# Macaron kernel with two attentions: the second attention projects its first batch between the last two groups of zone products, and the zone tail is dealt into its first two steps

**Profile.** The page is one execution under the profiler, slowest core; times in us unless marked ns, Lnnn a source line. Parts: engine busy times, 40 slices in busy tenths (PEclk is TensorE's granted clock), DMA queues, the critical chain, the costliest instruction groups (busy, mean ns, idle before and its releaser), DMA issues.

```text
span 1481.5 us, 27557 instructions
## 1 busy us (share of the span) xinstructions
PE 1425.8 (96%) x9728; PEld 1154.8 (78%) x9728; DVE 1102.9 (74%) x2433; ACT 977.9 (66%) x1759; POOL 595.4 (40%) x580
## 2 busy tenths in 40 slices
PE   6999999999999999999999999999989999989998
PEld 6888888765666665688888877999867777769998
DVE  3766777688888888477777787687778888866765
ACT  5556666657777777755665667877546666667886
POOL 4466667610000000026666666767501111146674
PEclk8999999999999999999999999999999999999999
DMA  6000000000000000020000002000000000000000
GB/s 180 1 1 1 1 1 1 1 0 1 2 1 1 1 1 1 2 88 1 1 0 1 1 8 79 1 2 1 1 1 2 2 2 1 2 2 1 16 15 29
DMA packets 13320, 16.87 MB, mean 11 GB/s; under 512 B 768, under 2 KB 10496, under 8 KB 12928
## 3 DMA queue, kind: packets, MB, share of 16 engines
q1 hardware_dynamic: 13184, 15.11, 3.3%
HBM read 13.01 MB, written 2.10 MB: 10 GB/s over the span
## 4 chain that ended last, share of the span: by engine, by line
PE 85%; DVE 8%; ACT 3%; issue 3%; DMA 1%; POOL 1%; SPq 0%; DVEq 0%; POOLq 0%; ACTq 0%
PE PS L646 20%; PE PS L674 10%; PE PS L1781 9%; PE PS L1798 8%; PE PS L799 5%; PE PS L819 5%; PE PS L807 4%; PE PS L170 2%; PE PS L1183 2%; PE PS L778 2%; PE PS L1187 2%; PE PS L1158 2%; PE PS L1140 1%; PE PS L1168 1%; PE PS L1207 1%
## 5 line engine op out<-in xcount | busy, mean ns | idle before, releaser
L543 POOL TENSOR_TENSOR RR<-AR,RR 128x512 fp32r<-128x512 f32 x150 | 193.9, 1292 | 470.6 <-ACT RR L574 464.3
L610 ACT ACTIVATE AR<-PS 128x512 f32<-128x512 f32 x224 | 133.9, 598 | 164.9 <-PE PS L646 162.6
L512 DVE TENSOR_TENSOR AR<-AR,PS 128x512 f32<-128x512 f32 x224 | 153.3, 685 | 116.6 <-PE PS L646 113.9
L918 ACT ACTIVATE AR<-PS 128x512 f32<-128x512 f32 x256 | 152.4, 603 | 85.9 <-PE PS L807 85.1
L995 DVE TENSOR_REDUCE AR<-PS 128x2 f32<-128x512 f32 x256 | 172.0, 684 | 21.8 <-PE PS L799 20.9
L646 PE MATMUL PS<-XHI,WG 128*128 128x512 f32 x448 | 177.1, 395 | 0.0
L646 PE MATMUL PS<-XHI,WU 128*128 128x512 f32 x448 | 174.8, 390 | 0.9 <-DVE AR L512 0.7
L516 DVE TENSOR_TENSOR AR<-AR,PS 128x512 f32<-128x512 f32 x224 | 153.8, 687 | 8.1 <-POOL RR L543 0.5
L1876 ACT ACTIVATE PS<-PS 128x1024 f32<-128x1024 f32 x96 | 96.8, 1009 | 58.9 <-PE PS L1781 58.6
L1781 PE MATMUL PS<-XHI,SL 128*128 128x256 f32 x576 | 133.6, 287 | 2.1 <-DVE XTR L1945 2.1
L2053 POOL CAST SL<-ZW 128x1024 fp32r x96 | 100.1, 1043 | 85.7 <-PE PS L1798 85.1
(11 more groups left out here) (281 smaller groups left out, 3465.4 us busy)
## 6 DMA issues: line engine op xcount, KB each, us to landing
X<-in_x SPq DMA_DIRECT2D x4, 512.0 KB, 6.6
out_x<-X SPq DMA_DIRECT2D x4, 512.0 KB, 3.2
AR<-in_w SPq DMA_DIRECT2D x1, 1792.0 KB, 11.5
XT<-in_w SPq DMA_DIRECT2D x1, 1608.0 KB, 6.5
AR<-in_zone_up SPq DMA_DIRECT2D x6, 256.0 KB, 5.3
AR<-in_zone_down SPq DMA_DIRECT2D x6, 256.0 KB, 5.6
XT<-in_sel SPq DMA_DIRECT2D x1, 896.0 KB, 6.1
SM<-in_small SPq DMA_DIRECT2D x1, 857.5 KB, 7.2
```

What stands on the lines that cost most here:

```text
L512: v.tensor_tensor(PRD[:, m % 2, :], SIL[:, m % 2, :], bank(2 + m % 2), ALU.mult).then_inc(S.prod, 1)
L543: g.tensor_tensor(HL[k % 3], GAT[:, m % 2, :], HH[k % 3].bitcast(F32), ALU.subtract).then_inc(S.h_lo, 1)
L610: act.activation(SIL[:, m % 2, :], bank(m % 2), ACT.Silu).then_inc(S.silu, 1)
L918: act.activation(PT[:, g % 2, k, 2 * jp:2 * jp + 2, :], bank(2 + m % 2).rearrange("p (j q) -> p j q", j=2), ACT.Exp, scale=SC0).then_inc(S ...
```

**Old kernel.**

- time, median of 3 runs: 1480.92 us (1480.69 to 1482.76)
- time of the profiled execution: 1483.31 us
- its span, first to last instruction: 1481.5 us
- PE busy: 1425.8 us (96%)
- DVE busy: 1102.9 us (74%)
- ACT busy: 977.9 us (66%)
- POOL busy: 595.4 us (40%)
- mean granted TensorE clock: 0.993 of full

**Reference program.**

```python
x = x + 0.5 * _L0_ffn_ref(_layernorm(x), ...)   # stage f0: experts
x = x + _L0_attn_ref(_layernorm(x), ...)        # stage a0: attention
x = x + 0.5 * _L0_ffn_ref(_layernorm(x), ...)   # stage f0 again
x = x + 0.5 * _L1_ffn_ref(_layernorm(x), ...)   # stage f1: zones
x = x + _L1_attn_ref(_layernorm(x), ...)        # stage a1: the second attention
x = x + 0.5 * _L1_ffn_ref(_layernorm(x), ...)   # stage f1 again
```

```python
c_q = h_t @ W_DQ + b_DQ
c_kv = h_t @ W_DKV + b_DKV
...
scores = jnp.einsum('bhsd,bhtd->bhst', q, k) * scale
attn = jax.nn.softmax(scores, axis=-1)
o = jnp.einsum('bhst,bhtd->bhsd', attn, v_c)
```

**Change tried.**

- TensorE: `project(0)` moves from step -2, m = 0, to a place ahead of `down(47)`, the last group of zone products, and writes banks 0 and 1. The three tail pieces behind `down(47)` move into the attention: `back(15)` to step -2, m = 3; `next_turn(14)` to step -2, m = 5; `next_turn(15)` to step -1, m = 3. The 12 filler matmuls of `keep_busy(pe, bank(0), 12)` go. The wait for the constant blocks moves from `project(0)` to `head_keys(0, 0)`, which gets a wait for `sums(15)` too.
- ScalarE: `sums(15)` moves behind the three copies of batch 0.
- VectorE: behind batch 0's `low_inputs`, `vals` and `stacks` (step -2, m = 1) come `next_copy(13)` and `stats(14)`; at m = 4 `next_normed(14)`, `add(15)`, `stats(15)`; at m = 6 `next_copy(14)`; in step -1 at m = 1 `next_normed(15)` and at m = 4 `next_copy(15)`.
- GpSimd: the constant blocks are written behind `next_power(13)`; `next_power(14)` and `next_power(15)` come behind them.

```diff
@@ a1_pool
-            g.wait_ge(N.xn, normed_before(n))
+            g.wait_ge(N.rstd, normed_before(n) - 2)
...
             g.memset(MM1, 0.0).then_inc(S.zero, 1)
+            g.wait_ge(S.zero, 1)
+            for b in (NB - 2, NB - 1):
+                next_power(g, n - 1, b)
@@ a1_pe
+        def projected(b):
+
+            return (bank(5), bank(4)) if b else (bank(0), bank(1))
...
-                    pe.wait_ge(S.blank, 7)
-                pe.matmul(bank(5)[:, 0:SEQ], WKAP2, xf_of(b), start=True, stop=True)
+                o, ov = projected(b)
+                pe.matmul(o[:, 0:SEQ], WKAP2, xf_of(b), start=True, stop=True)
...
             def head_keys(b, q):
+                if b == 0 and q == 0:
+                    pe.wait_ge(S.blank, 7)
+                    pe.wait_ge(ST[n - 1].sum, counts(n - 1).sum + NB)
...
-                    if m == 0 and far:
+                    if m == 0 and far and i > -2:
                         project(i + 2)
+                    if m == 3 and i == -2:
+                        Z.back(NB - 1)
+                    if m == 5 and i == -2:
+                        Z.next_turn(NB - 2)
+                    if m == 3 and i == -1:
+                        Z.next_turn(NB - 1)
...
+            Z = ZTAIL["pe"]
+            project(0)
+            Z.down(NZ - 1)
             for i in range(-2, NB):
                 step(i)
@@ a1_act, step
+                    if m == 0 and i == -2:
+                        ZTAIL["act"].sums(NB - 1)
@@ a1_dve, step
+                    if m == 1 and i == -2:
+                        Z.next_copy(NB - 3)
+                        Z.stats(NB - 2)
+                    if m == 4 and i == -2:
+                        Z.normed(NB - 2)
+                        Z.add(NB - 1)
+                        Z.stats(NB - 1)
+                    if m == 6 and i == -2:
+                        Z.next_copy(NB - 2)
+                    if m == 1 and i == -1:
+                        Z.normed(NB - 1)
+                    if m == 4 and i == -1:
+                        Z.next_copy(NB - 1)
@@ f1_pe, end
-            down(NZ - 1)
-            if early(n):
-                next_turn(NB - 2)
-            back(NB - 1)
-            if early(n):
-                keep_busy(pe, bank(0), 12)
-                next_turn(NB - 1)
+                ZTAIL["pe"] = names(dict(down=down, back=back, next_turn=next_turn))
+            else:
+                down(NZ - 1)
+                back(NB - 1)
```

More of the change, by code:

```diff
@@ L271, in next_normed @@
             last.then_inc(N.xn, 1)
-        TAIL, FRONT = {}, {}
+        TAIL, FRONT, ZTAIL = {}, {}, {}
         def to_zones(n):
@@ L1122, in project @@
                     pe.wait_ge(S.prep_copy, 4)
-                    pe.wait_ge(S.blank, 7)
-                pe.matmul(bank(5)[:, 0:SEQ], WKAP2, xf_of(b), start=True, stop=True)
-                pe.matmul(bank(5)[:, SEQ:2 * SEQ], T.wdqs, xf_of(b), start=True, stop=True)
+                o, ov = projected(b)
+                pe.matmul(o[:, 0:SEQ], WKAP2, xf_of(b), start=True, stop=True)
+                pe.matmul(o[:, SEQ:2 * SEQ], T.wdqs, xf_of(b), start=True, stop=True)
                 for k in range(2):
-                    last = pe.matmul(bank(4)[:, SEQ + k * 32:SEQ + (k + 1) * 32], xf_of(b)[:, k * P:(k + 1) * P], T.wckv,
+                    last = pe.matmul(ov[:, SEQ + k * 32:SEQ + (k + 1) * 32], xf_of(b)[:, k * P:(k + 1) * P], T.wckv,
                                      start=True, stop=True)
@@ L1266, in inputs @@
                 wait(act, S.kp_pe, NQ1 * b)
-                act.activation(KXH1, bank(5)[:, 0:SEQ], ACT.Identity, bias=B1K2)
+                act.activation(KXH1, projected(b)[0][:, 0:SEQ], ACT.Identity, bias=B1K2)
                 wait(act, S.qs, b)
-                act.activation(QX1, bank(5)[:, SEQ:2 * SEQ], ACT.Identity, bias=T.b1q)
+                act.activation(QX1, projected(b)[0][:, SEQ:2 * SEQ], ACT.Identity, bias=T.b1q)
             def rounded(b):
-                act.activation(QH1, bank(5)[:, SEQ:2 * SEQ], ACT.Identity, bias=T.b1q).then_inc(S.qh, 1)
+                act.activation(QH1, projected(b)[0][:, SEQ:2 * SEQ], ACT.Identity, bias=T.b1q).then_inc(S.qh, 1)
             def head_keys(b, q):
@@ L1339, in vals @@
                 wait(v, S.av, 2 * (b - 3))
[L1340 removed]
+                v.tensor_tensor(VA1[:, b % 4, :, :], projected(b)[1][:, SEQ:SEQ + 64].rearrange("p (k d) -> p k d", k=2),
                                 T.bckv.unsqueeze(1).to_broadcast([P, 2, 32]), ALU.add).then_inc(S.v, 1)
@@ L1345, in low_inputs @@
                 wait(v, S.kp_pe, NQ1 * b)
-                v.scalar_tensor_tensor(KXL1[0:64, :], bank(5)[0:64, 0:SEQ], B1K2[0:64, :], KXH1[0:64, :].bitcast(F32),
+                v.scalar_tensor_tensor(KXL1[0:64, :], projected(b)[0][0:64, 0:SEQ], B1K2[0:64, :], KXH1[0:64, :].bitcast(F32),
                                        ALU.add, ALU.subtract).then_inc(S.kl, 1)
@@ L1435, in step @@
                         early_route_dve(n + 1, m, ROUTE_A1)
+            Z = ZTAIL["dve"]
             for i in range(-2, NB):
@@ L1914, in f1_act @@
                     early_high(n, (14, 18, 24, 30).index(z) + 4)
-            sums(NB - 1)
+            if early(n):
+                ZTAIL["act"] = names(dict(sums=sums))
+            else:
+                sums(NB - 1)
         def f1_dve(n):
@@ L2014, in f1_dve, with normed @@
             if early(n):
[L2015 to L2023, removed]
+                def normed(b):
+                    next_normed(v, n, b, turned_back(b))
+                ZTAIL["dve"] = names(dict(add=add, stats=stats, next_copy=next_copy, normed=normed))
+            else:
+                add(NB - 1)
         def f1_pool(n):
@@ L2059, in f1_pool @@
             if early(n):
-                for b in range(NB - 3, NB):
-                    next_power(g, n, b)
+                next_power(g, n, NB - 3)
         PER, TILES0 = P // E0, E0 * I0 // P
```

**Effect.** New time over old: 0.9955, so close to no change.

The changed kernel takes 1474.82 us (median of 20 runs, 1472.94 to 1480.8), the kernel before, on the same chips, 1482.05 us (20 runs). The ratio is 0.9955 (95% interval 0.9949 to 0.9961): 6.7 us faster, between 5.8 and 7.6; the two medians lie 7.2 apart. Forecast were 7.3.

A forecast was written before the change was run, and what follows sets the result against it. TensorE was taken as the bound, waiting at the seam on the zone stage's tail, 13.15 us for work needing much less. 9.14 - 1.43 - 0.04 - 0.39 = 7.3 us takes the median from 1480.92 to 1473.6 us, range 1472.3 to 1474.9.

The forecast's parts named there:

- First key product: TensorE at the seam, step -2: the first key product moves from 1079.25 to 1070.11, 9.14 us earlier.
- The data's chain: From project(0)'s start through ScalarE's copies: 1.43 + 1.99 us, ready at 1069.52, ahead of TensorE's 1070.11.
- The new waits: Ahead of the first key product: sums(15) at 1069.4, deciding only if 0.7 us longer; constant blocks written beside project(0), down(47).
- The late maximum: VectorE, step -2: 2.50 us of tail work into a wait of 1.07; first maximum 1.43 us late, between 0 and 2.50.
- next_normed(15): VectorE, step -1, behind stacks(1): 0.64 us ahead of an idle 0.60, so 0.04 us given back.
- next_copy(15): VectorE, step -1, ahead of the piece at 1093.88: 0.39 us given back in full, as no idle time precedes it.
- Sum: Whole seam: 9.14 - 1.43 - 0.04 - 0.39 = 7.3 us gained, carried into the attention's full stretch.
- The rivals: Other outcomes: clock falls again 0.13, dealt work better covered 0.12, no gain to speak of 0.09, slower 0.04.
- the rival: TensorE's clock falls again in steps -2 and -1, costing 1.8 us: 1475.4 us; chance 0.13.
- The clock's reason: Six fillers in step -2 run at full clock, 1.34 us not 2.24, since the longer wait, 2.18, is gone.

The follow-up runs named there:

- deal_only: The changed kernel with project(0) behind down(47) instead of ahead of it, tail still dealt; 0.9960 of the kernel before, 5.9 us saved (4.0 to 8.0).
- no_fill: The changed kernel without the fillers of steps -2 and -1 too; 0.9961 of the kernel before, 5.8 us saved (3.9 to 7.9).
- hoist_only: The kernel before with project(0) ahead of down(47) and ScalarE's and GpSimd's part; tail and 12 fillers stay one block; 0.9987 of before, 1.9 us saved.
- twice: The changed kernel with four more VectorE instructions, results unused, ahead of next_normed(14); 0.9962 of the kernel before, 5.6 us saved (3.6 to 7.7).
- spread: The changed kernel with add(15) and stats(15) moved to step -1, batch 15's normalising, turn and copy to step 0; 0.9942 of before, 8.6 us saved.

**Why the prediction was right, and where its terms were off.**

- *First key product.* Forecast 4.20 behind `next_turn(13)`, measured 4.27; gain 9.14 forecast, 9.07 measured. Its parts, with the forecast in brackets: until TensorE is free 0.28 (0.19), projection 1.22 (1.23), last group 1.52 (1.44), six fillers 1.25 (1.34). The data's chain took 3.41 from the projection's start in deal_only (3.42), where it decided; in no_fill it was the sum.
- *The new waits.* `sums(15)` ended at 1068.37, 0.66 ahead of the first key product; I had 0.7. So the new wait is hidden by the six fillers and is the next to decide without them, as no_fill shows. The constant blocks were written from 1062.36 to 1063.39, before `project(0)` began and not beside it as forecast. A thing that the prediction did not look at is the zeroing of a tile behind them in GpSimd's list, which waits for `down(47)`; it cost nothing here and 1.35 us in hoist_only.
- *The late maximum.* 1.43 forecast; 5.21 - 3.85 = 1.36 measured, and `project(1)` 1.34 less early than the first key product. twice and spread show the term from both sides in their traces, by adding 1.28 and by taking it away.
- *`next_normed(15)`.* 0.04 forecast, nothing lost: `project(1)` 7.73 early and the key copies behind it (1082.97, answering to 1091.85 before) 7.73 too.
- *`next_copy(15)`.* This term was mis-sized: 0.39 forecast, 0.20 measured (7.73 to 7.53). The prediction read the row at 1093.88 as following on a maximum with no idle time. But from the start of that maximum (1093.16) to that row were 0.72 us, and the copy in the changed kernel starts 0.60 behind its maximum (1084.28); the copy adds 0.33 to the list (1084.88 to 1085.21), and 0.60 + 0.33 - 0.72 = 0.21 are left.
- *Sum.* 7.3 forecast, 7.53 in the trace, 6.7 (5.8 to 7.6) in the runs. The median forecast, 1473.6, was made on 1480.92, the median of three runs; over 20 runs the kernel before has 1482.05, and 7.3 less is 1474.75, beside 1474.82. So the gain was forecast well, and the time itself came out 1.2 us above the forecast because of the starting point. It lies at the very edge of the prediction's own range, 1472.3 to 1474.9. The bounds named for that range don't add up to it: a late maximum of 0.3 gives 1472.5, one of 2.5 gives 1474.7, and with fillers 0.9 later 1475.6.
- *The rivals.* The clock did not fall in either trace of the changed kernel, and waits of 1.41 and 0.41 did not do it. The rule of the Trainium skill that I set against this ("TensorE: Matmul & The Clock Gate", A second HAM failure mode: psum-queue depth-cycling) did not act in the changed kernel. In the traces of no_fill and twice the clock fell, with the fillers gone or with waits of 0.50 and 1.97 in place of none and 1.41; so the rival had more for it than I had thought. Its cost was a little too high: 4.47 is from a timeline and 2.68 from the chain, whose rows are counted otherwise. The timeline of hoist_only has 2.84 for the same instructions, so the fall cost 1.63 there and not 1.8. No step of the attention behind step 0 grew a wait, as 180.27 and 180.19 of 182.55 us show.
- *The clock's reason was not shown.* I took the full clock because the longer of the two waits ahead of the fall was gone. The clock did hold, but in hoist_only it held behind a wait of 2.31 too. That the long wait was the cause is thus not shown, and this step may have come true by another reason, or by luck.

What stays open: why the clock fell in the kernel before behind waits of 0.81 and 2.18 and held in hoist_only behind 0.80 and 2.31. One trace of each can't tell chance from cause, nor what the longer work between the waits did. The spread of the runs goes with the clock, but where it was lost in them is not known: of the 48 runs of the kernel before beside the experiments, the 8 with a mean granted clock of 0.992 or 0.993 took 1484.2 to 1486.3 us, the 10 with 0.997 or 0.998 took 1480.2 to 1482.6. The two longest of the changed kernel's 20 runs, 1480.8 and 1479.86, list 0.947 and 0.994; the others list 0.995 to 0.999.

**What to carry to other kernels.**

At a seam between two stages, look for the first instruction of the next stage whose inputs have long been ready, and ask what stands ahead of it in each engine's list. Tail work that several engines pass to one another belongs in the waits of the next stage's first steps, each piece no longer than the wait that it goes into: here 2.5 us into a wait of 1.07 cost 1.36, and cutting that piece in two won it back. Price a filler by what the clock does without it, not by its own time; but three of the six ahead of the first key product could go in one trace with the clock at 1.00, so try each.

**What the runs showed of the hardware.**

Removing 12 matmuls that nobody reads made the kernel 2.4 us slower. In its trace TensorE, granted 1.2 GHz since a wait of 2.18, stayed at that level over the work that followed an idle 3.91. A wait of 2.31 left the clock at 2.4 GHz in one trace, one of 1.97 was followed by a fall in another. And the work ahead of the seam, the same in all these kernels, did not take the same time: `next_turn(13)` starts at 1063.56 in one trace of the changed kernel and at 1064.76 in the other, at 1065.91 before and at 1069.40 in hoist_only. The clock of the first 40 us does not tell these apart by itself (0.87 in hoist_only and before, 1.00 in deal_only, where that turn starts at 1065.81). So a single trace's span says little about a change of a few us, but distances from a fixed point inside it repeated within 0.02 in the one kernel that was traced twice.
